# Order and engines of the hidden-chunk splits in the last feed-forward layer of a two-layer transformer

### What does this kernel compute?

```python
x = x + attn0(layernorm(x)); x = x + ffn0(layernorm(x))
x = x + attn1(layernorm(x))
# _L1_ffn_ref, on layernorm(x); w1_q (1024, 256) and w2_q (256, 1024) hold -1, 0, 1
h = jnp.einsum('bsd,fd->bsf', x, w1_q) + b1
h = jax.nn.gelu(h, approximate=False)
out = jnp.einsum('bsf,df->bsd', h, w2_q) + b2
x = x + out
```

### Which lines change?

On TensorE, the products `up1` of chunks 0 to 2 of tile 1 are put ahead of `down1(0)`. On VectorE, `split_low` of tile 1 is put ahead of the splits of chunks 6 and 7 of tile 0. Chunks 1, 4 and 6 of tile 1 are split by GpSimd, behind its last bias addition, with a semaphore of their own; what waits for a low half counts accordingly.

```diff
+        LAST_ON_POOL = (1, 4, 6)
+        def low_halves(n):
+            first = up_index(1, 1, 0)
+            on_pool = [f for f in LAST_ON_POOL if first + f <= n]
+            return n + 1 - len(on_pool), len(on_pool)
+        def wait_low_half(e, n):
+            others, on_pool = low_halves(n)
+            if n - up_index(1, 1, 0) in LAST_ON_POOL:
+                e.wait_ge(hlast_done, 2 * on_pool)
+            else:
+                e.wait_ge(hlo_done, others)
+        def split_last(e, f):
+            a, b = columns(1, 1)
+            n = up_index(1, 1, f)
+            h = hid[:, n % NFR, 0:b - a]
+            done = 2 * LAST_ON_POOL.index(f)
+            e.wait_ge(gate_done, n + 1)
+            pool.tensor_copy(hhi[:, f, a:b], h).then_inc(hlast_done, 1)
+            e.wait_ge(hlast_done, done + 1)
+            pool.tensor_tensor(hlo[:, f, a:b], h, hhi[:, f, a:b], ALU.subtract).then_inc(hlast_done, 1)
...
-            e.wait_ge(hhi_done, n + 1)                     # split_hidden
+            e.wait_ge(hhi_done, low_halves(n)[0])
...
-                    e.wait_ge(hlo_done, up_index(1, t, f) + 1)   # down1
+                    wait_low_half(e, up_index(1, t, f))
...
             turn1(1)                                       # TensorE's order
+            for n in range(3):
+                up1(1, n)
             down1(0)
-            for n in range(8):
+            for n in range(3, 8):
                 up1(1, n)
             down1(1)
...
-                    e.wait_ge(hlo_done, n - NFR + 1)       # gelus
+                    wait_low_half(e, n - NFR)
...
             ln_norm(e, 3, 1)                               # VectorE's order
-            for n in range(5, 8):
+            split_hidden(e, 1, 0, 5)
+            split_low(e, 1, 1)
+            for n in range(6, 8):
                 split_hidden(e, 1, 0, n)
-            split_low(e, 1, 1)
             for n in range(8):
-                split_hidden(e, 1, 1, n)
+                if n not in LAST_ON_POOL:
+                    split_hidden(e, 1, 1, n)
             after_down1(0)
             after_down1(1)
...
             add_bias(1)                                    # GpSimd's order
+            for f in LAST_ON_POOL:
+                split_last(e, f)
```

More of the change, by code:

```diff
@@ L290, in build @@
         hlo_done = sem("hlo_done")
+        hlast_done = sem("hlast_done")
         down_ready = sem("down_ready")
```

### What does the profiler show before the change?

The page is one execution under the profiler, slowest core; times in us unless marked ns, Lnnn a source line. Parts: engine busy times, 40 slices in busy tenths (PEclk is TensorE's granted clock), DMA queues, the critical chain, the costliest instruction groups (busy, mean ns, idle before and its releaser), DMA issues.

```text
span 202.7 us, 4487 instructions; the slowest of 8 cores (200.9 to 202.7 us)
## 1 busy us (share of the span) xinstructions
PE 178.0 (88%) x1672; PEld 105.8 (52%) x1672; DVE 164.5 (81%) x352; ACT 102.2 (50%) x236; POOL 107.7 (53%) x105
## 2 busy tenths in 40 slices
PE   7398787999999999759999699599899987999794
PEld 2155752444454544325556355266554766888571
DVE  6567979978796964995787999987999999894675
ACT  2035799779988772615764633232423241525540
POOL 5253620089999999550452638750647665533110
PEclk9958999999999999976999999969999999999999
DMA  4649999997000000000000000220000120000001
GB/s 108 202 122 252 299 289 325 333 276 222 3 0 3 2 0 3 0 0 3 0 3 0 2 3 0 45 51 13 13 3 0 34 49 13 3 0 3 0 0 52
DMA packets 13684, 13.83 MB, mean 68 GB/s; under 512 B 5632, under 2 KB 12000, under 8 KB 13408
## 3 DMA queue, kind: packets, MB, share of 16 engines
q1 hardware_dynamic: 12960, 13.03, 23.1%
q10 hardware_dynamic: 704, 0.52, 1.2%
HBM read 12.24 MB, written 0.26 MB: 62 GB/s over the span
## 4 chain that ended last, share of the span: by engine, by line
PE 37%; DVE 30%; issue 8%; ACT 5%; POOL 4%; ACTq 0%; DVEq 0%; POOLq 0%
PE psum L723 7%; PE psum L710 6%; PE psum L670 5%; PE psum L755 4%; DVE xn L359 3%; PE psum L904 3%; ACT area L1212 3%; PE psum L788 2%; DVE mneg L1415 2%; DVE area L1543 2%; DVE area L1565 2%; DVE area L1563 2%; DVE mneg L1486 2%; PE psum L729 2%; DVE area L1538 2%
## 5 line engine op out<-in xcount | busy, mean ns | idle before, releaser
L1212 ACT ACTIVATE area<-psum 128x320 f32<-128x320 f32 (+1 forms) x96 | 42.2, 496 | 18.2 <-PE psum L710 16.6
L1486 DVE TENSOR_REDUCE mneg<-psum 128x1 f16<-128x1024 f32 x31 | 37.1, 1221 | 10.4 <-PE psum L670 10.4
L710 PE MATMUL psum<-area 128*128 128x320 f16 (+1 forms) x96 | 28.7, 338 | 1.1 <-ACT area L1212 0.7
L723 PE MATMUL psum<-area 128*32 128x160 f32 (+1 forms) x512 | 23.2, 301 | 0.3 <-DVE thr L1428 0.3
L670 PE MATMUL psum<-area 128*128 128x512 f16 x62 | 19.0, 388 | 2.5 <-DVE mneg L1486 2.3
L1822 POOL TENSOR_TENSOR area<-area 128x512 f32<-128x512 f32 (+1 forms) x11 | 14.3, 1300 | 9.1 <-DVE area L1543 9.1
L723 PEld LDWEIGHTS psum<-area 128*32 128x32 f32 x512 | 13.1, 112 | 10.0 <-issue 6.5
L710 PEld LDWEIGHTS psum<-area 128*128 128x128 f16 x96 | 9.1, 98 | 16.9 <-ACT area L1212 9.3
L1805 POOL TENSOR_SCALAR t<-area,thr 128x1408 f16<-128x1408 f32 (+2 forms) x4 | 12.1, 3032 | 9.6 <-DVE thr L1428 9.5
L348 POOL TENSOR_SCALAR rstd<-mv 128x1 f32<-128x1 f32 (+2 forms) x12 | 2.8, 234 | 26.5 <-DVE mv L341 26.5
L904 PE MATMUL psum<-wo_s,area 128*128 128x256 f32 x64 | 15.1, 381 | 0.2 <-ACT area L1257 0.2
(11 more groups left out here) (142 smaller groups left out, 418.0 us busy)
## 6 DMA issues: line engine op xcount, KB each, us to landing
area<-f1w SPq DMA_DIRECT2D x2, 1024.0 KB, 15.0
wq_s<-wq SPq DMA_DIRECT2D x1, 2048.0 KB, 12.8
wo_s<-wo SPq DMA_DIRECT2D x1, 2048.0 KB, 18.9
area<-w SPq DMA_DIRECT2D x2, 704.0 KB, 8.0
area<-x_in SPq DMA_DIRECT2D x4, 256.0 KB, 7.4
area<-vals SPq DMA_DIRECT2D x32, 32.0 KB, 1.9
area<-w SPq DMA_DIRECT2D x1, 640.0 KB, 10.7
wk_s<-wk SPq DMA_DIRECT2D x1, 512.0 KB, 8.4
```

The costliest lines, as they stand in the source:

```text
L710: MM(bank(score_bank(step, part))[:, 0:heads * group_size(step)], KT[:, j, kt * P:(kt + 1) * P], q, start=True, stop=True).then_inc(st_rea ...
L723: last = MM(psum[QD * h:QD * h + QD, 7, 0:n], V0[:, kt, GJ[r][1], :], prob0[:, step % PR, h * n:(h + 1) * n], start=(kt == 0), stop=(kt == ...
L1212: act.activation(prob0[:, step % PR, part * n:(part + 1) * n], bank(score_bank(step, part))[:, 0:n], ACT.Exp, scale=float(D0) ** -0.5).the ...
L1486: dve.tensor_reduce(mneg[:, which:which + 1], psum[:, b:b + 2, :], AX.XY, ALU.max, negate=True).then_inc(max_done, 1)
```

### How long did it take before?

| | |
|---|---|
| median of 3 runs | 203.65 us (203.48 to 204.79) |
| the profiled execution's time | 204.5 us |
| its span on the slowest core | 202.7 us |
| spans of the 8 cores | 200.9 to 202.7 us |
| busy: TensorE / VectorE / ScalarE / GpSimd | 88 / 81 / 50 / 53 % |
| granted TensorE clock, mean | 0.958 of full speed |

### Faster or slower?

The kernel now needs 0.75% more time.

The change made the kernel slower: the ratio to the kernel before is 1.0075 (95% interval 1.0043 to 1.0107), about 1.5 us at 204 us. Over 8 runs each the medians are 206.12 us after (lowest 205.36) and 204.57 us before (lowest 203.48). Both medians include some executions that were slow for reasons outside the kernel; the ratio leaves these out.

A forecast was written before the change was run, and what follows sets the result against it. VectorE was taken to bound the kernel where the change acts. Gains and give-backs summed to zero (199.45 + 0.2 against 199.62); 0.1 us for engines disturbing each other was added, giving 203.75 us, range 203.2 to 204.3.

The forecast's parts named there:

- The two gains: Last tile: low half starts 0.84 us earlier, first gelu near 194.6; VectorE makes five splits, 2.4 us instead of 3.8.
- The step that failed: TensorE after tile 1's first three chunks: sixteen output products, at most 2.00 us, then chunk 3's gelu near 197.0.
- The sum of zero for the rest: End of last tile: GpSimd's chunk 6 at 199.45 plus 0.2 us for two more products, against 199.62 before.
- The 0.1 us for collisions: Added because engines disturb each other: VectorE's subtraction at 192.83 took 0.85 us, not 0.29, during GpSimd's bias addition.
- strongest way to the other side: Sixteen products nearer 1.7 us, no split collisions: gelu 7 ends near 198.6, chunk 6 near 199.25, time about 203.35 us.

### Why was the prediction wrong?

I forecast 203.75 us, within 203.2 to 204.3, so next to no change against 203.65. The kernel came out slower, at 1.0075 times the time of before (about 1.5 us more), and its fastest run took 205.36 us.

The main cause of the loss is TensorE's clock. With the output products of the other tile moved behind tile 1's first products, nothing was left to run between tile 1's transposes and the arrival of its low half. On core 1, from its last product before them (over at 190.81) to the next (193.54), TensorE worked for 0.41 us in 2.73. On seven of eight cores the granted clock fell from 2.4 to 1.2 GHz in this stretch, 1.2 to 1.7 us behind the start of the last normalisation. It was back only at 4.6 to 5.1 us, behind most of the 28 products that stood next on the path to the end. With that gap filled by five useless products the kernel took 0.9991 times the time of before (0.9973 to 1.0008), and the clock held on all cores; this shows it. With the output products put back in the gap instead, the clock also held on all cores and the ratio was 1.0003 (0.9982 to 1.0024). The Trainium skill, "TensorE: Matmul & The Clock Gate", section "What's actually happening", says that a gate sets the clock by how busy the engine has been, to one of two rates; the granted clock of 1.00 and 0.50 in this trace agrees.

Point by point, with times behind the start of the last normalisation as +; a forecast time is turned into one by taking off the 192.25 of the kernel before:

- The two gains, an earlier low half and fewer splits for VectorE, were predicted as a first gelu near 194.6, which is +2.35 us. On the core that kept its clock it came at +2.33. On core 1, at half clock, it came at +2.54. VectorE's fewer splits saved time too. With GpSimd's splits alone, both orders as before, the last residual started at 7.50 us and not at 7.86. Right in mechanism.
- The step that failed: "TensorE works through the other tile's sixteen output products, at most 2.00 us, from 194.8 to about 196.6." The bound of 2.00 us came from a stretch at full clock, and I took that clock for granted where the change had taken TensorE's work away. The products took 2.64 to 2.88 us on the seven cores, and started at +3.14 or +3.15 us where +2.57 was possible. On core 1 that is 0.57 us by the twelve products ahead and 0.91 us by the sixteen, 1.48 us, which the end got in full: 9.34 against 7.86 us.
- The gap followed from my own times, and I did not price it. With the low half begun at 193.68 and 0.42 us long, tile 1's first products start near 194.1, and in the kernel before the transposes were over at 193.22. The output products ran from 193.06 to 195.06, over just that time. I took them for work that could be moved at no price. They were also what kept the clock up.
- The sum of zero for the rest was right at full clock. I forecast chunk 3's gelu near 197.0 (+4.75), measured +4.74 on the core that kept its clock; the end of GpSimd's chunk 6 at 199.45 (+7.2), measured +7.16; the last residual, by a sum of zero, at 7.86, measured 7.86. GpSimd's four instructions in a row set this end: 1.73 us measured, 1.75 by the forecast times (197.7 to 199.45, where two splits of 0.85 make 1.70). On VectorE two errors cancelled in part: the five gelus took 1.49 us, not 1.75, but its last split was over at +7.30, not at +7.0.
- The 0.1 us for collisions was a guess at the wrong place. At full clock the end of the change did not need it (7.86 us with the collisions in), because GpSimd was last. The collisions themselves are larger: subtractions by VectorE beside GpSimd took 0.54 us in place of 0.29. With GpSimd's splits alone, 0.36 us of gain were left, against the 0.56 to 0.76 us that I had expected of it before that run, with splits at full speed. The Trainium skill, "SBUF — State Buffer", section "Who interferes with whom", has a VectorE instruction with two SBUF inputs contend with a GpSimd one that reads SBUF; the 0.54 us against 0.29 agree.
- The "strongest way to the other side" looked for a kernel faster by 0.3 us (its own times, chunk 6 at 199.25 and 0.2 us for the products, give 0.17). The real danger lay on the slower side. There the prediction had a chance of 0.03 for more than 1%, and no mechanism.
- How the parts add up at a steady clock: GpSimd alone saves 0.36 us, the two orders alone cost 0.18 us, together they give 0.00. So behind the new orders GpSimd saves 0.18 us, not 0.36. That this comes from the late bunch of five gelus is my reading, not tested. The early low half with GpSimd but TensorE's old order gives 7.78 us, 0.28 us worse than GpSimd alone: the two splits that it pushes back are what the old order's output products wait for, so tile 1's first products started at +3.04 us and not at +2.75.

### What carries over to other kernels?

Before moving work off an engine's queue to let something urgent pass, look at what the engine does in the hole: on TensorE, add up the idle stretches around the move and the short work between them, and price everything behind it at 1.2 GHz as well as at 2.4. Where the hole can't be avoided, a few products on zeros that end when the data arrives are a cheap guard; here they were worth the whole loss of 1.5 us, though the guarded kernel (0.9991) was not shown to be faster than the one before. GpSimd's splits alone, with both orders as before, made no hole and shortened the stage by 0.36 us; in the whole kernel's time (0.9990, 0.9971 to 1.0008) that is not clear of noise. When work is shared between VectorE and GpSimd, price their subtractions as a pair, 0.54 us and not 0.29, where they can meet.

### What did the runs show of the hardware?

Whether the clock falls differs from core to core of one execution, with the same instructions and the same gap to within 0.02 us. In the change core 5 kept it and in the run without GpSimd cores 0 and 7, while core 7 of the change, with the same distances behind its last normalisation, lost it. What decides between the cores was not tried.

Among the seven the low stretch also lies differently. On core 7 it goes from +1.2 to +4.6 us, on core 2 from +1.7 to +5.1, on the others between these. The later it ends, the more of the sixteen output products it covers: they took 2.64 us on core 7 and 2.88 us on core 2, and the last residual started at 9.16 and 9.41 us. These windows are of core 0 of the changed kernel, where the fall came at +1.2 us, earlier than on core 1 and like there in the idle time ahead of tile 1's first product (191.43):

```profile
189.50:191.50 2.00, 0.47 (x3) 0.27 (x4) 1.93 (x5) 0.37 (x1) 0.73 (x2) 0.82 0.00 0
191.50:193.50 2.00, 2.00 (x16) 1.79 (x17) 1.42 (x7) 1.10 (x3) 0.48 (x2) 0.50 0.00 0
193.50:195.50 2.00, 2.00 (x20) 1.67 (x18) 0.61 (x2) 0.00 (x0) 0.23 (x1) 0.83 0.00 0
```

No single idle stretch here was long: 1.40 and 0.92 us. In the kernel before, the first of them alone, with the output products right behind the transposes, did not bring the clock down on any core.

A VectorE subtraction with both inputs in SBUF that starts 0.02 to 0.04 us behind a GpSimd addition or subtraction ends 0.14 to 0.16 us behind GpSimd's end, whatever its own length: 192.23 to 193.08 beside GpSimd's bias addition (192.20 to 192.92) on core 1 of the change, 199.90 to 200.44 beside its subtraction (199.86 to 200.29). Where VectorE was first it kept its 0.29 us and GpSimd's copy took 0.41 us:

```profile
198.54 0.29 DVE L499 TENSOR_TENSOR area<-area 128x128 f16<-128x128 f32 x1
...
198.56 0.41 POOL L482 CAST area<-area 128x128 f16<-128x128 f32 x1 [2.72 <-ACT area L1294]
```

At 195.04 on this core, where only the last 0.10 us of a VectorE subtraction overlapped it, the same copy took 0.29 us.
